# A decoder megakernel: the order of TensorE in the linear attention, and of ScalarE and GpSimd in the first cross-attention

## The diff under test

Three `pipeline` lists get another order; no instruction is added or taken away. In TensorE's list of the linear attention, `energy(1)` goes ahead of `weighted(0)`, `project_k` ahead of `weighted(1)`, and `output` ahead of `project_u`. In ScalarE's list of the cross-attention, `copy_t` (the transposed context and tokens, PSUM to SBUF) goes ahead of `exps`. In GpSimd's, `normalized(0)` goes from behind `fold(0)` to behind `mask_q`.

```diff
@@ linear_attention, TensorE
-            pipeline(pe, UN, [(energy(0), 1), (transposed, 0), (weighted(0), 1), (energy(1), 1), (project_q, 0),
-                              (weighted(1), 1), (project_k, 0), (project_u, 0), (output, 1), (values, 0)])
+            pipeline(pe, UN, [(energy(0), 1), (transposed, 0), (energy(1), 1), (weighted(0), 1), (project_q, 0),
+                              (project_k, 0), (weighted(1), 1), (output, 1), (project_u, 0), (values, 0)])
@@ cross_attention, ScalarE
-            pipeline(act, NB, [(exps, 2), (copy_t, 1), (exps_at(1), 2), (copy_kq, 1), (copy_a, 3), (exps_at(2), 2)])
+            pipeline(act, NB, [(copy_t, 1), (exps, 2), (exps_at(1), 2), (copy_kq, 1), (copy_a, 3), (exps_at(2), 2)])
@@ cross_attention, GpSimd
-            pipeline(g, NB, [(fold(2), 3), (normalized(2), 3), (fold(0), 2), (normalized(0), 2), (biased, 2), (fold(1), 2), (mask_q, 1),
+            pipeline(g, NB, [(fold(2), 3), (normalized(2), 3), (fold(0), 2), (biased, 2), (fold(1), 2), (mask_q, 1), (normalized(0), 2),
                             (normalized(1), 2)])
```

## The program it belongs to

```python
# x: 32 x 112 x 256, ctx: 32 x 375 x 256
x = x + linear_attention(layernorm(x))      # 8 heads of 32
x = x + cross_attention(layernorm(x), ctx)  # 16 heads of 16
x = x + moe_layer(layernorm(x))             # causal attention over the batch axis, 8 experts
x = x + gated_recurrence(layernorm(x))
x = x + linear_cross_attention(layernorm(x), ctx)
x = x + int8_projection(layernorm(x))

# linear_attention
q, k = elu(h @ Wq.T + bq), elu(h @ Wk.T + bk)
u, v = silu(h @ Wu.T + bu), silu(h @ Wv.T + bv)
out = (einsum('bhnd,bhmd->bhnm', q, k) * lower_triangle) @ v
y = (u * rms_norm(out, scale)) @ Wo.T + bo

# cross_attention: the softmax runs over the 112 queries, for each key and head
s = einsum('nlhd,nshd->nlhs', q, k) / 4
y = einsum('nlhs,nshd->nlhd', softmax(s, axis=1), v) @ Wo + bo
```

## Baseline

| | before |
|---|---|
| time, median of 3 runs | 3015.95 us (3014.47 to 3017.78) |
| the profiled execution: its own time | 3010.61 us |
| its span | 3008.9 us |
| busy over the span: PE, DVE, ACT, POOL | 82%, 60%, 43%, 27% |
| one step of the cross-attention (639.82 to 656.83 us) | 17.01 us |
| PE, DVE, ACT and POOL busy from 622 to 656 us (two steps) | 32.95, 27.73, 25.05, 22.01 of 34 us |
| granted TensorE clock there | 1.00 of full speed |
| one step of the linear attention (159.28 to 177.82 us) | 18.54 us |
| PE, DVE, ACT and POOL busy from 160.2 to 178.8 us (one step) | 14.49, 13.35, 5.22, 1.33 of 18.6 us |
| granted TensorE clock in the linear attention, 30 to 310 us | 0.96 |

### Profiler output for the unedited kernel

One profiled execution on the slowest core, in us unless ns is written; L12 is line 12 of the kernel. 1 busy time (PEld: TensorE's weight loads), 2 busy tenths in 40 slices (PEclk: granted clock), 3 DMA queues, 4 the chain that ended last, 5 costly groups with the idle time before them and its releaser, 6 DMA issues. The chain is left out here.

```text
span 3008.9 us, 47500 instructions
## 1 busy us (share of the span) xinstructions
PE 2461.4 (82%) x15892; PEld 1785.9 (59%) x15892; DVE 1813.3 (60%) x4249; ACT 1290.4 (43%) x3228; POOL 817.5 (27%) x761
## 2 busy tenths in 40 slices
PE   5877599999995997998999999696887878367743
PEld 3555356666664776568989989464555555235532
DVE  6666678888876886420000000343699989768859
ACT  2222167777773454332222222132566666335521
POOL 1000056666663443600000000530112111044412
PEclk9999799999997998999999999797999999689965
DMA  2000101010004101601212211420000000100001
GB/s 73 1 0 0 33 27 32 28 32 27 29 21 153 60 32 63 177 27 36 65 59 65 64 58 61 136 65 27 15 21 15 22 14 11 29 11 18 18 11 49
DMA packets 134909, 126.76 MB, mean 42 GB/s; under 512 B 44416, under 2 KB 126151, under 8 KB 133880
## 3 DMA queue, kind: packets, MB, share of 16 engines
q1 hardware_dynamic: 120632, 103.99, 11.6%
q0 software_dynamic: 5760, 12.87, 1.4%
q10 hardware_dynamic: 8384, 8.24, 0.9%
HBM read 82.26 MB, written 40.95 MB: 41 GB/s over the span
## 5 line engine op out<-in xcount | busy, mean ns | idle before, releaser
L1792 DVE COPY ex_y<-ex_ps_y 112x512 f32<-112x512 f32 x40 | 27.7, 692 | 518.0 <-PE ex_ps_y L1759 518.0
L1759 PE MATMUL ex_ps_y<-moe_w,ex_hT 128*112 128x256 f32 x1280 | 282.9, 379 | 0.0
L844 ACT ACTIVATE ca_es<-ca_scores,ca_nm 125x112 f32<-125x112 f32 x1024 | 257.3, 402 | 36.1 <-DVE ca_nm L703 36.1
L1781 ACT ACTIVATE ex_hT<-ex_ps_h 128x448 f32<-128x448 f32 x160 | 86.9, 543 | 407.3 <-PE ex_ps_h L1749 407.3
L1749 PE MATMUL ex_ps_h<-ex_xT,moe_w 128*128 128x224 f32 x1280 | 250.4, 354 | 1.1 <-ACT ex_xT L1773 1.1
L1759 PEld LDWEIGHTS ex_ps_y<-moe_w,ex_hT 128*112 128x112 f32 x1280 | 223.3, 177 | 46.8
L1749 PEld LDWEIGHTS ex_ps_h<-ex_xT,moe_w 128*128 128x128 f32 x1280 | 243.4, 191 | 4.3 <-ACT ex_xT L1773 1.5
L1823 POOL DMA_INDIRECT co_rows<-expert_out,moe_batch_slots x64 | 63.2, 988 | 637.3 <-issue 637.3
L703 DVE TENSOR_REDUCE ca_nm<-ca_scores 125x8 f32<-125x896 f32 x192 | 198.8, 1076 | 59.1 <-PE ca_scores L792 59.0
L905 POOL TENSOR_TENSOR ca_folded<-ca_es 125x896 f32<-125x896 f32 x96 | 200.1, 2084 | 37.8 <-ACT ca_es L844 31.6
L792 PE MATMUL ca_scores<-ca_qm,ca_kT 64*125 64x448 f32 x768 | 180.4, 573 | 4.3 <-ACT ca_es L844 2.1
(11 more groups left out here) (471 smaller groups left out, 5836.3 us busy)
## 6 DMA issues: line engine op xcount, KB each, us to landing
moe_w<-L_ffn_moe_w SPq DMA_DIRECT2D x16, 1024.0 KB, 18.8
ca_ct<-ctx SPq DMA_DIRECT2D x32, 375.0 KB
expert_in<-ma_zeros SPq DMA_DIRECT2D x7, 1280.0 KB
ex_xr<-expert_in SPq DMA_DIRECT2D x40, 224.0 KB, 2.8
expert_out<-ex_y SPq DMA_DIRECT2D x40, 224.0 KB, 2.3
ck_ct<-ctx ACTq DMA_DIRECT2D x16, 375.0 KB
ck_ct<-ctx SPq DMA_DIRECT2D x16, 375.0 KB
lc_cx<-context_by_head SPq DMA_DIRECT2D x64, 64.0 KB
```

What stands on the lines that cost most here:

```text
L844: last = nc.scalar.activation(es[:, t, a * S:(a + 1) * S], ps_s[0:TN, 2 * i + h // 4, h % 4 * S:(h % 4 + 1) * S], ACT.Exp, bias=nm[:, t, a ...
L1759: last = nc.tensor.matmul(ps_y[p % 2][0:S, b * D:(b + 1) * D], hT[:, p % 2, f, b * S:(b + 1) * S], w2s[:, p // PER, f], start=f == 0, stop ...
L1781: nc.scalar.activation(hT[:, p % 2, 2 * h:2 * h + 2].rearrange("p f n -> p (f n)"), ps_h[h][:, 0:2 * R2], ACT.Gelu).then_inc(g_done[h], 1)
```

## Forecast, written ahead of the run

The prediction took TensorE to set the pace in the cross-attention and VectorE's order to be the chain in the linear attention. It summed 3016 - 15 - 3 = 2998 us, between 2987 and 3009 us.

## On the chip

Run time went down by 0.68%.

The changed kernel takes 2996.52 us (median of 7 runs, 2991.3 to 3005.32) against 3016.3 us for the kernel before, timed beside it (7 runs, 3014.47 to 3021.13). The ratio is 0.9932, with a 95% interval of 0.9918 to 0.9946: 20 us less. The profiled execution took 2992.53 us, with a span of 2990.8 us.

The account below looks back on a forecast made before the run.

Parts of the forecast that it names:

- The wait of TensorE for the copied transposes: Cross-attention: with the copy first, TensorE's 0.53 us wait ahead of the key projection goes; 31 steps x 0.5 us is 15 us.
- Nothing behind the copy slips: Cross-attention: the exponential follows the copy until about 657.8 us, and the next group still starts at 658.20 us.
- The way to a slower kernel by late transposes: Cross-attention: late transposes delay exponentials some 0.6 us beyond slack in 32 steps, linear attention gains nothing: about 3024 us; slower: 0.04.
- GpSimd's order costs and brings nothing: Cross-attention: GpSimd gets mask and folds earlier or at the same time; moving its normalization costs nothing, its reader being next step.
- The linear attention gains 3 us, by the wait for the masked energies only: Linear attention: only the 0.37 us for masked energies can go from VectorE's chain; 0.2 us x 16 items, 3 us.
- frees TensorE earlier where nobody waits for it: Linear attention: the third projection, 1.68 us of work, moves into the 1.83 us gap ahead of the value projection.
- the 0.2 us a step that the prediction counted at the full clock: Linear attention: the 1.62 us wait for the query exponential shrinks by half of 0.37 us, 0.2 us for each of 16 items.
- the granted clock, which the prediction put into its range as chance: Linear attention: the clock, 0.96 on average, can shift its low stretches either way, most of the range's width.

## Review

### Why the prediction was right in sum, and where a step of it failed

The prediction was 2998 us, between 2987 and 3009 us; 2996.52 us was measured. The main cause of the gain is ScalarE's order in the cross-attention: with that alone changed the kernel took 2999.76 us against 3015.46 us (ratio 0.9948, 0.9931 to 0.9964), 15.7 us of the 20 us.

**The wait of TensorE for the copied transposes, 0.5 us in each of 31 steps, 15 us.** Right, and a little small. TensorE was busy for 32.95 of 34 us, and its wait of 0.53 us ahead of the key projection was the only clear one. ScalarE had stood idle for 3.32 us in front of an exponential, with the transposes ready behind it in its program order for some 0.2 us before the exponential began and for 2.1 us before the copies did. With the copy first, the wait is gone in all 31 steps behind the first, and the step went from 17.01 to 16.42 us, in the changed kernel and with ScalarE's order alone. The gain is 0.59 us, 0.06 us above the idle time that the row showed: the modelled end of a matmul row lies 0.07 us behind the start of the next one where no wait stands between them (647.79 and 647.72 us), so a wait between two rows is that much longer than the profile prints it. Over 31 steps this is 18.3 us, and the stage became 18.0 us shorter. The Trainium skill, "PSUM — Partial Sum Buffer", section "Engine vs sequencer instructions", says that the queues of ScalarE, VectorE and GpSimd are strictly first in, first out. The trace agrees: the copy, whose transposes had ended at 654.75 us, began at 656.83 us, after the exponential ahead of it in the list, although ScalarE stood idle until 654.98 us.

**Nothing behind the copy slips.** Right. The exponential now ends later relative to its subtraction, but the group behind it waits 0.63 us for its maximum, where it waited 0.34 us. The way to a slower kernel by late transposes didn't come about: they end at 645.15 us, and the copy starts at 645.26 us. (By its own terms that way gives about 3027 us and not 3024 us: 3016 us, 32 times 0.6 us more, and 31 times half of 0.53 us less.)

**GpSimd's order costs and brings nothing.** Right, as far as the interval tells: with it alone changed, the kernel took 3013.53 us against 3015.46 us (ratio 0.9994, 0.9984 to 1.0004), the step stayed at 17.06 us, and with ScalarE's order alone the step is already as short as in the changed kernel.

**The linear attention gains 3 us, by the wait for the masked energies only.** The total came near (2 us with the linear attention alone changed), but by luck: a gain and a loss, each about three times the 3 us, nearly cancel. This is the step that failed: the third projection was said to move into a gap where it "frees TensorE earlier where nobody waits for it". The list has two halves that pull against each other. With the second energy product ahead of the first weighted product, and nothing else, the kernel took 3006.13 us against 3016.59 us, 10 us less (ratio 0.9967, 0.9955 to 0.9978). With the key projection and the output product moved ahead, and nothing else, it took 3028.16 us against 3015.46 us (ratio 1.0034, 1.0021 to 1.0047), a loss of 10 us by the ratio. With both it took 3013.52 us, 2 us less (ratio 0.9993, 0.9983 to 1.0004). In the changed kernel, putting the second half back brought it from 2996.52 to 2987.27 us (ratio to the kernel before 0.9905, 0.9882 to 0.9928, against 0.9932, 0.9918 to 0.9946).

Of the 0.2 us a step that the prediction counted at the full clock, 0.15 us came. Such steps alternate between two lengths, about 18.53 and 18.64 us before and about 18.38 and 18.49 us with the energies alone, which is 2.4 us over 16 steps. The wait for the masked energies was not covered whole: in the changed kernel 0.26 us of the 0.37 us stands ahead of the second energy product, and VectorE's wait for the query exponential went from 1.62 to 1.53 us. The rest of both effects goes with the granted clock, which the prediction put into its range as chance.

TensorE waits several times in each step of the linear attention, and in some steps the clock falls from 2.4 to 1.2 GHz for a few microseconds: four matmuls of the energies that take 1.76 us then took 3.32 us. What such a stretch costs depends on what it falls on. Before, it fell mostly on the energies and the query projection, which hold up VectorE by way of the query exponential: the six steps with a low stretch took 20.49 us on average, 1.9 us above the others (one of them, of 21.83 us, met two stretches). With the energies moved it falls on the value projection and the energies behind it, and six such steps took 19.62 us, 1.2 us above. The unchanged linear attention shows the same difference: in the profiles of the kernels with ScalarE's or GpSimd's order alone changed, the five steps whose low stretch fell on the value projection, or on it and the energies, took 18.89 to 20.09 us, 19.65 us on average.

With the output product ahead of the third projection, TensorE is idle for 1.27 us for the squares and for 0.83 us for the gate right before the output product, where it had been idle for 0.64 us in all; the 1.83 us of idle time ahead of the value projection were moved rather than used. The clock then fell in 13 of 14 steps with this half alone, in 9 of 14 in the changed kernel and in 3 of 14 once the half was put back, and it fell on the output product, which the residual waits for: in the changed kernel the mean of one of its matmuls rose from 399 to 520 ns, and VectorE's wait for it from nothing to 6.2 us.

That the clock falls more often with this half shows beyond single profiles. The granted clock over the whole kernel, which every timed run has, was 0.9244 on average before (21 runs), 0.9182 with this half alone (6 runs) and 0.9262 with the energies alone (10 runs); with both halves it was 0.9220 (10 runs). With ScalarE's order alone changed it was 0.9230 (4 runs, 0.922 to 0.924), in the changed kernel 0.9206 (7 runs, 0.917 to 0.923), and 0.9265 once the half was put back (4 runs, 0.923 to 0.929).

The Trainium skill describes another kernel, in bf16, in "TensorE: Matmul & The Clock Gate", section "A second HAM failure mode: psum-queue depth-cycling": there, frequent short idle times between groups of matmuls let the clock swing between its two levels. The linear attention agrees with that by its clock of 0.89 to 0.98, with idle times of about 2 us at most inside its steps; the cross-attention, with 0.53 us of idle time in a step before and none in the changed kernel, has 1.00 from 384 to 900 us.

What stays open: each count of low stretches is from one profile, and the linear attention as it was before took 284.4, 285.9 and 292.0 us in three of them, with 6, 6 and 9 of 14 steps in a low stretch. So the 9 of the changed kernel against the 6 of before prove nothing by themselves; the timed runs decide. Nor do the profiles account for the whole gain of the energies: the stage became 5.9 us shorter in them (285.9 to 280.0 us), where the timed runs gained 10 us. Why the clock falls more often with the idle time ahead of the output product than ahead of the value projection wasn't taken apart, nor was the key projection's move tried without the output product's.

### What to carry to other kernels

On an engine that runs in program order, look at the idle time in front of an instruction and ask what stands ready behind it: a copy that another engine needs goes ahead of work whose own input comes later, as long as the group behind has slack for the delay. A stage that moves into a gap is only worth its time if the stages that now stand in front of it don't wait instead. Where TensorE waits often, compare the mean time of one matmul by group in both kernels: it shows on which product the low clock falls. And time the two halves of a reordering apart, since one can pay for the other.

### What the runs showed of the hardware

An order of TensorE that changed neither the work nor its total idle time by much changed the granted clock of the stage: 0.96 before, 0.89 with the key projection and the output product moved ahead alone, 0.98 with the energies moved ahead and the two others left (beside the new order of ScalarE). The stage took 285.9, 298.5 and 276.7 us. These are single profiles; the same order as before had 0.94 and 0.96 in two others, and the clock over the whole kernel in all timed runs goes the same way (0.9244, 0.9182 and 0.9265 on average). A matmul of 128x256 took 379 ns at the full clock, by the median, and one of 128x448 took 539 ns; groups of four of the latter grew from 1.76 to 3.32 us in a low stretch.
